# An adaptive-norm transformer block: the fourth value chunk evicted ahead of the next sequence's sum of squares

### What is the reference?

```python
h = _layernorm(x) * (1 + ca) + sa
# attention
normed = h * rsqrt(mean(h * h, axis=-1) + EPS)
q, k, v = split(normed @ W_qkv.T + b_qkv)          # 16 heads of 64
scores = where(causal_mask, -inf, einsum('bqhd,bkhd->bhqk', q, k))
attn = softmax(scores, axis=-2)
z = einsum('bhqk,bkhd->bqhd', attn, v)
x = x + ga * (z @ W_o.T + b_o)
# experts: group-limited top-6 of 32, a shared and an anchor expert
h = _layernorm(x) * (1 + cb) + sb
x = x + gb * (routed(h) + shared(h) + 0.1 * anchor(h))
```

### What was edited?

In step 1 VectorE's instructions for value chunk 3 are issued ahead of the squares of the next sequence's norm, instead of behind them. No instruction is added or removed.

```diff
@@ -1900,14 +1900,14 @@
                     if u == 0 and is_first(b):
                         norm(1, 1, 1)
-                    if u == 1 and not is_last(b):
-                        norm(b + 1, 1 - par, 2)
                     if u == 0:
                         value_rows(b, par, 2, pS[0])
                         if not below(b, 3):
                             sort_groups(dve, b - 3)
                     if u == 1:
                         value_rows(b, par, 3, pS[0])
+                        if not is_last(b):
+                            norm(b + 1, 1 - par, 2)
                         if not below(b, 3):
                             group_ranks(dve, b - 3)
```

### Where does the old version spend its time?

One profiled execution on the slowest core, in us unless ns is written; L12 is line 12 of the kernel. 1 busy time (PEld: TensorE's weight loads), 2 busy tenths in 40 slices (PEclk: granted clock), 3 DMA queues, 4 the chain that ended last, 5 costly groups with the idle time before them and its releaser, 6 DMA issues.

```text
span 1424.3 us, 36934 instructions
## 1 busy us (share of the span) xinstructions
PE 1371.7 (96%) x11022; PEld 1187.9 (83%) x11022; DVE 1093.9 (77%) x4926; ACT 970.4 (68%) x3363; POOL 915.5 (64%) x1797
## 2 busy tenths in 40 slices
PE   6999999999999999999999997999999999999997
PEld 4788888888888888887877876889999999999997
DVE  4778888888888888888888875767777766666665
ACT  3998988989989989989888985343433333343342
POOL 2657778778778677677677686466654444444453
PEclk9999999999999999999999998999999999999999
DMA  8500110110100101111101112011111111111110
GB/s 189 148 29 22 32 36 23 40 29 24 44 25 23 45 24 26 43 23 37 31 24 31 34 22 54 26 48 41 39 40 40 42 36 28 38 35 34 38 35 9
DMA packets 76411, 56.51 MB, mean 40 GB/s; under 512 B 32735, under 2 KB 69954, under 8 KB 76224
## 3 DMA queue, kind: packets, MB, share of 16 engines
q1 hardware_dynamic: 65120, 35.75, 9.6%
q0 software_dynamic: 11104, 18.44, 5.3%
HBM read 37.00 MB, written 19.03 MB: 39 GB/s over the span
## 4 chain that ended last, share of the span: by engine, by line
PE 55%; DVE 18%; POOL 14%; ACT 6%; issue 5%; DMA 1%; POOLq 0%; SPq 0%; DVEq 0%; ACTq 0%
PE bank L947 12%; PE bank L432 9%; DVE s_sb L1864 9%; PE bank L434 8%; PE bank L433 8%; PE bank L935 6%; PE bank L1587 5%; ACT s_sb L1748 4%; PE bank L1602 4%; POOL token_ids L643 3%; POOL vn L1414 2%; DVE zT_lo L1850 2%; DVE hmul L1831 1%; DVE v_sb L1846 1%; POOL rstd L456 1%
## 5 line engine op out<-in xcount | busy, mean ns | idle before, releaser
L1748 ACT ACTIVATE s_sb<-s_sb,smin 128x256 f32<-128x256 f32 (+1 forms) x1024 | 454.9, 457 | 88.0 <-DVE smin L1864 88.0
L1864 DVE CUSTOM_DVE_ANT_0 s_sb<-bank,causal 128x256 f32<-128x256 f32 (+1 forms) x1024 | 296.4, 351 | 6.7 <-PE bank L1587 6.1
L1414 POOL TENSOR_TENSOR vn<-v_sb,rz 128x256 f32<-128x256 f32 x256 | 158.2, 622 | 151.2 <-DVE rz L1855 149.6
L1010 ACT ACTIVATE act_sb<-bank 128x512 f32<-128x512 f32 x138 | 82.6, 598 | 209.7 <-PE bank L434 209.6
L1587 PE MATMUL bank<-qk_sb 64*128 64x256 f32 (+1 forms) x2048 | 202.1, 337 | 11.5 <-DVE v_sb L1846 11.5
L1748 ACT ACTIVATION_READ_ACCUMULATOR s_sb<-s_sb,smin 128x1 f32 x1024 | 206.9, 202 | 0.0
L1587 PEld LDWEIGHTS bank<-qk_sb 64*128 64x128 f32 x2048 | 166.1, 187 | 47.0 <-DVE v_sb L1846 18.7
L789 POOL DMA_INDIRECT out_dram<-y_sb,ids_sb x69 | 71.6, 1038 | 206.0 <-DVE y_sb L1103 192.4
L1602 PE MATMUL bank<-s_sb,vn 128*64 128x256 f32 (+1 forms) x2048 | 196.5, 333 | 3.4 <-POOL vn L1414 2.1
L432 PE MATMUL bank<-wgu_hi,hT_hi 128*128 (+1 forms) x483 | 181.7, 376 | 2.5 <-DVE hT_lo L1065 2.5
L947 PE MATMUL bank<-wd,hidT 128*128 (+1 forms) x1518 | 181.2, 275 | 0.7 <-ACT hidT L1015 0.7
(11 more groups left out here) (241 smaller groups left out, 3349.9 us busy)
## 6 DMA issues: line engine op xcount, KB each, us to landing
mod_bc<-mod_table SPq DMA_DIRECT2D x32, 192.0 KB, 3.1
mod_bc<-mod_rows SPq DMA_DIRECT2D x32, 128.0 KB, 3.0
token_rows<-hrow SPq DMA_DIRECT2D x32, 128.0 KB, 2.6
token_rows<-x_all SPq DMA_DIRECT2D x32, 128.0 KB, 2.5
token_rows<-mod_bc SPq DMA_DIRECT2D x32, 128.0 KB, 2.6
stage<-in_L_attn_W_qkv_dram SPq DMA_DIRECT2D x1, 1536.0 KB, 8.8
token_rows<-cw SPq DMA_DIRECT2D x32, 48.0 KB, 1.7
ids_sb<-token_ids,place_sb POOLq DMA_INDIRECT x72, 2.7
```

Source lines behind the costliest of these rows:

```text
L1414: pool.tensor_tensor(vn[:, j % 4].rearrange("p k (h d) -> p k h d", d=DH), v_sb[:, :, j * P:(j + 1) * P].rearrange("p k (h d) -> p k h d", ...
L1748: ins = act.activation(s_sb[:, n, cols], s_sb[:, n, cols], ACT.Exp, bias=smin[:, n, k:k + 1], scale=-1.0, accum_out=zsum[:, j % 4, k, h:h ...
L1864: ins = dve.tensor_tensor_reduce(s_sb[:, n, cols], pS[j % 2 * 2 + h][:, cols], causal[:, cols], 1.0, 3e38, ALU.add, ALU.min, smin[:, n, k: ...
```

### How fast was the old version?

| | before |
|---|---|
| median of 3 runs | 1424.43 us |
| the profiled execution: its time / its span | 1426.02 / 1424.3 us |
| busy: PE, VectorE, ScalarE, GpSimd | 96%, 77%, 68%, 64% of the span |
| squares of the norm (L1831), each of 64 | min 261, median 292, max 739 ns |
| value evictions (L1846), each of 128 | min 657, median 691, max 693 ns |
| TensorE matmuls idle until a value eviction | 11.5 us, 23 times |
| TensorE weight loads idle until a value eviction | 18.7 us, 31 times |
| GpSimd's power rrms (L1403) in the stretch below | starts at 486.00 us, 0.70 us |

### What did the forecast say?

A chain of waits passing between TensorE, VectorE, ScalarE and GpSimd was taken to bound the kernel. A likely loss of 21 x 0.2 = 4.2 us, less about 1 us of gains elsewhere, gave 1428 us, range 1419 to 1436.

### Did it help?

About level: a run takes 0.16% more time than it did.

The changed kernel takes 1426.7 us (median of 22 runs, 1424.9 to 1428.08) against 1424.67 us (22 runs, 1423.07 to 1425.65) before: a ratio of 1.0016, with a 95% interval of 1.001 to 1.0022. It is slower by about 2.0 us.

What follows compares the result with a forecast made beforehand.

Steps and rivals of the forecast that it cites:

- The freed wait: Second step: TensorE's 0.45 us wait for the value chunk's eviction goes, but at best 0.05 us is gained at the masks.
- The sum of squares ends later: Second step, VectorE: squares behind the eviction end 0.20 to 0.60 us later; through GpSimd's counts TensorE loses 0.2 to 0.6 us.
- 0.20 us later, or 0.60 us if the square is held up: VectorE's squares and epsilon end at 486.11, 0.20 us later; 0.60 us if GpSimd's value scaling still holds the first square.
- TensorE met the counts with no room to spare: Third step: GpSimd, without a gap, ends the routing counts at 490.75 and TensorE takes them at 490.81.
- The sum, 21 x 0.2 = 4.2 us less 1 us: Over about 21 sequences (4th to 24th): 4.2 us lost likely, 12.6 us at worst, less about 1 us of gains elsewhere.
- The gain elsewhere: About 1 us of gains, taken off the loss in the 21 sequences; the prediction doesn't say where.

### Why was the prediction right in direction and in the main path, and too large in size?

**The main cause.** The change takes away a wait of TensorE that later waits covered, and lengthens the chain that does set the period: GpSimd's value scalings, group score, normalization of the next sequence and routing counts, which TensorE takes in the third step. A steady sequence grew from 26.22 us to 26.27 us, and to 26.46 us in some (8 of 20 in one trace, 1 of 20 in another). The number that shows it: with GpSimd's routing weights moved behind the counts, so that the counts come 1.2 us earlier, the changed kernel takes 1422.81 us instead of 1428.03 us in the same series of runs, less than the kernel before (1425.12 us there). The same move in the kernel before brought only 0.7 us (1424.46 us).

**The forecast and the outcome.** I had forecast 1428 us, 3.6 us more than the 1424.43 us known then; measured were 2.0 us more. That is 0.16%, which lies in the class "within 0.2%" that I had given a chance of 0.28, and not in "slower", which I had given 0.50.

**The freed wait is worth next to nothing while the counts hold TensorE: right.** I had said that TensorE would arrive earlier and wait longer at the last mask, because the masks wait for ScalarE's exponentials, and that at best 0.05 us a sequence is gained. Measured: TensorE's 0.45 us before the scores are gone, 0.51 us stand before the transposes of the third step, which follow the last mask, and VectorE now stands 0.79 us for ScalarE; counted from the second step's reciprocal the transposes begin 0.01 us earlier. With the counts made early in both kernels the new order is 1.65 us faster than the old one (1422.81 against 1424.46 us); their traces have 0.7 us of it in 20 steady sequences and 1.2 us in the last six.

**The sum of squares ends later and the delay reaches TensorE through GpSimd's counts: right for the long sequences, another path in the usual ones.** In the long sequences it is just that: GpSimd stands 0.44 us for the sum of squares. With the group score moved ahead, which makes every sequence so, the kernel took 1430.88 us at 26.47 us a sequence. In the short ones no wait of GpSimd for the squares is listed. There its group score takes 0.34 us beside a square, instead of 0.26 us, the value scaling behind it ends later by that much, and the epsilon, stretched to 0.45 us, ends with that scaling (485.80 and 485.77 us). The counts come 0.06 us later. I had not foreseen this path; that it too ends in the counts is luck. With one small memset ahead of the group score, which leaves short sequences only, the kernel was as slow as without it (1426.58 us, ratio 1.0017), so the loss doesn't need the long sequences.

**0.20 us later, or 0.60 us if the square is held up: the mis-sized term.** Counted from the start of the reciprocal, the sum of squares with its epsilon ended 1.57 us later before (484.34 to 485.91) and 1.66 us later after (484.14 to 485.80): 0.09 us, not 0.20. In a long sequence it was 1.85 us (460.92 to 462.77): 0.28 us, not 0.60. I had counted from the first square. Before, that square began 0.18 us after the reciprocal's start and 0.03 us after the end of GpSimd's modulated input (484.49), which it needs; the eviction doesn't need it and begins, in the changed kernel, 0.09 us after the reciprocal's start.

**TensorE met the counts with no room to spare: right; that it did not yet wait: wrong.** It had waited some 0.17 us, though no wait is listed: from the transposes to the counts' matmul it took 0.82 us, and 0.65 us with the counts early. With the counts made earlier in the kernel before, its period fell from 26.22 to 26.13 us.

**The sum, 21 x 0.2 = 4.2 us less 1 us.** Measured in the traces: 20 periods cost 1.3 us more in one trace of the changed kernel (525.77 against 524.46 us) and 3.3 us in the other, 0.8 us of which is one unexplained sequence of 27.05 us. The gain elsewhere is there: the last six sequences take 161.66 us instead of 162.59 us, and all five traces with the new order lie at 161.66 to 161.86 us there, the three with the old order at 162.47 to 162.92 us. Which wait goes there I didn't isolate.

**What stays open.** From the 2nd to the last power start the two traces of the changed kernel are 0.3 and 2.3 us longer than the one trace of before, while the medians differ by 2.0 and 2.9 us. The profiled execution of before was 1.4 us above its own median; its granted clock over the whole span was 0.992. Among 33 executions of the kernel before in one series, the 9 with 0.994 or more have a median of 1424.13 us and the 11 with 0.992 or less 1426.28 us, so part of the spread goes with the clock. It doesn't explain the slowdown: in that series the changed kernel has 1427.77 us (3 executions) and 1428.05 us (7) by the same division. The 26.27 and 26.46 us are read from traces; how often each comes in the timed runs is not known.

### What carries over to other kernels?

A wait that is listed for the busiest engine may be worth nothing when that engine meets a later semaphore just in time: follow the other inputs of the next common wait before counting it as a gain. When an operation is moved, look at what the engine that it contends with runs at its new place (a square took 0.28 us, and 0.69 us beside a value scaling on GpSimd), and count its delay from the last thing that it really waited for. An in-order chain that another engine waits for, like GpSimd's here, passes even 0.06 us on; work in it that no engine waits for (a store's weights, 1.2 us) was better placed behind the result that TensorE waits for: 5.2 us in the changed kernel, 0.7 us in the one before.

### What did the runs show that I had not expected?

Two operations on VectorE and GpSimd that begin within 0.01 us of each other make two lengths of the same code: square 0.28 and group score 0.34 us, or square 0.34 and group score 0.20 us with the next square at 0.69 us; 26.27 or 26.46 us a sequence. One memset of 0.10 us ahead of the group score settled the order: no long sequence was left in its trace. And a wait of about 0.17 us on TensorE stood in no list of waits; only the distance between two of its matmuls (0.82 us against 0.65 us with the counts early) showed it.
